# Degree count of a graph kernel: block compares over edges in pairs, every operand of step one innermost

### Which function is being tuned?

```python
xn = _layernorm(x, axis=-1)                       # x: (6250, 256)
...
loops = jnp.arange(n_nodes, dtype=es.dtype)
col = jnp.concatenate([es[1], loops])             # es[1] = dst: (100000,), sorted
ones = jnp.ones(row.shape[0], dtype=x.dtype)
deg = jax.ops.segment_sum(ones, col, num_segments=n_nodes)
dis = jnp.where(deg > 0, deg ** (-0.5), 0.0).astype(x.dtype)
```

### Which lines change?

The one-hot buffers hold the columns in pairs, with the two of a pair side by side as the innermost dimension. A constant `pairs`, built once at the start of the stage, holds each number twice, so that both inputs and the output of the compare have an innermost step of one. TensorE reads every second element of the buffers.

```diff
-    tiles, places = part.take([2, BT, NT], BF16), part.take([2, BT, P], BF16)
+    tiles, places = part.take([2, BT // 2, NT, 2], BF16), part.take([2, BT // 2, P, 2], BF16)
+    pairs = part.take([P, 2], BF16)
...
         for out, dst, width in ((tiles, c.dst_high, NT), (places, c.dst_low, P)):
-            last = v.tensor_tensor(out[:, n % 2, :, :], c.iota16[:, 0:width].unsqueeze(1).broadcast_to([P, BT, width]),
-                                   dst[:, ds((s * BLOCKS + n) * BT, BT)].unsqueeze(2).broadcast_to([P, BT, width]),
-                                   ALU.is_equal)
+            shape = [P, BT // 2, width, 2]
+            two = dst[:, ds((s * BLOCKS + n) * BT, BT)].rearrange("p (a b) -> p a b", b=2)
+            last = v.tensor_tensor(out[:, n % 2, :, :, :], pairs[:, 0:width, :].unsqueeze(1).broadcast_to(shape),
+                                   two.unsqueeze(2).broadcast_to(shape), ALU.is_equal)
         last.then_inc(hot, 1)
...
         @block.vector
         def _(v):
+            v.tensor_copy(pairs, c.iota16[:].unsqueeze(2).broadcast_to([P, P, 2])).then_inc(paired, 1)
+            v.wait_ge(paired, 1)
...
-                        last = pe.matmul(counts, tiles[:, n % 2, t, :], places[:, n % 2, t, :], start=False, stop=False,
-                                         skip_group_check=True)
+                        last = pe.matmul(counts, tiles[:, n % 2, t // 2, :, t % 2], places[:, n % 2, t // 2, :, t % 2],
+                                         start=False, stop=False, skip_group_check=True)
```

More of the change, by code:

```diff
@@ L1221, in count_degrees @@
     part.at = NBLOCKS * P + P
-    tiles, places = part.take([2, BT, NT], BF16), part.take([2, BT, P], BF16)
+    tiles, places = part.take([2, BT // 2, NT, 2], BF16), part.take([2, BT // 2, P, 2], BF16)
+    pairs = part.take([P, 2], BF16)
     xn = part.take([TS, D])
     st, mo, rstd = part.take([TS, 6]), part.take([TS, 2]), part.take([TS])
-    hot, used = c.sem("count_onehots"), c.sem("onehots_used")
+    hot, used, paired = c.sem("count_onehots"), c.sem("onehots_used"), c.sem("count_iota_paired")
     vec, root, turned, copied = c.sem("norm1_vec"), c.sem("norm1_root"), c.sem("norm1_turned"), c.sem("norm1_copied")
```

### What does the profiler show before the change?

How to read it: one execution, slowest core, us unless ns; L and a number is a source line. 1 busy time by engine, 2 the same in 40 slices (tenths; PEclk the granted TensorE clock), 3 DMA queues, 4 the chain that set the end, 5 groups by cost and what they waited for, 6 DMA issues and landing times. The chain is left out here.

```text
span 3792.8 us, 59555 instructions
## 1 busy us (share of the span) xinstructions
PE 2848.7 (75%) x19422; PEld 2053.8 (54%) x19422; DVE 2424.5 (64%) x7098; ACT 1109.3 (29%) x2236; POOL 1616.0 (43%) x1648
## 2 busy tenths in 40 slices
PE   2552488888697788865849993158999996997998
PEld 1450255555365454444738993137777774665454
DVE  6975788877344344436785557578788862887444
ACT  1211122333142010101313331235444421343554
POOL 1001476766003777751103333657777762342000
PEclk9665679999898999887869997569999997998999
DMA  5102444444103554534522332854444434111000
GB/s 147 74 29 81 147 141 136 157 151 148 45 29 131 162 163 147 164 120 149 163 80 85 96 93 92 264 171 131 126 128 127 127 97 150 50 39 43 20 25 24
DMA packets 235150, 422.27 MB, mean 111 GB/s; under 512 B 33157, under 2 KB 174649, under 8 KB 229659
## 3 DMA queue, kind: packets, MB, share of 16 engines
q0 software_dynamic: 71136, 193.95, 17.8%
q1 hardware_dynamic: 149154, 169.45, 13.3%
q10 hardware_dynamic: 14620, 55.77, 4.0%
HBM read 318.48 MB, written 100.57 MB: 110 GB/s over the span
## 5 line engine op out<-in xcount | busy, mean ns | idle before, releaser
L1156 POOL DMA_INDIRECT scr<-xn_table,src_i x476 | 453.1, 952 | 191.6 <-issue 161.4
L1156 POOL DMA_INDIRECT scr<-h_table,src_i x392 | 371.8, 948 | 326.3 <-issue 325.1
L1156 POOL DMA_INDIRECT xnT<-xn_table,src_i x392 | 375.1, 957 | 259.5 <-issue 221.9
L1001 PE MATMUL psum<-scr 128*128 128x128 f32 (+1 forms) x3472 | 354.3, 259 | 88.5 <-issue 77.7
L1001 PEld LDWEIGHTS psum<-scr 128*128 128x128 f32 (+1 forms) x3472 | 330.4, 154 | 133.0 <-issue 97.8
L1008 DVE SCALAR_TENSOR_TENSOR agg<-psum,agg 128x256 f32 (+1 forms) x196 | 95.1, 485 | 238.3 <-PE psum L995 217.0
L2659 POOL DMA_INDIRECT scr<-xn_table,scr x112 | 118.5, 1058 | 256.0 <-PE psum L2733 173.0
L3946 PE MATMUL psum<-scr 128*128 128x512 f16 (+2 forms) x1197 | 209.0, 329 | 16.5 <-ACT scr L3884 9.8
L782 ACT ACTIVATE scr<-scr,agg 128x128 f16<-128x128 f16 x510 | 186.7, 397 | 88.8 <-DVE scr L765 82.3
L634 DVE TENSOR_SCALAR scr<-iota,scr 128x128 f16<-128x128 bf16 x710 | 187.6, 275 | 36.9 <-PE psum L685 30.7
L661 ACT ACTIVATE agg<-psum 128x392 f16<-128x392 f32 x208 | 103.3, 497 | 341.2 <-PE psum L685 340.9
(11 more groups left out here) (501 smaller groups left out, 6561.4 us busy)
## 6 DMA issues: line engine op xcount, KB each, us to landing
adjacency_table<-agg ACTq DMA_DIRECT2D x13, 1568.0 KB, 6.1
scr<-adjacency_table ACTq DMA_DIRECT2D x13, 1568.0 KB, 7.6
expert_results<-scr SPq DMA_DIRECT2D x56, 256.0 KB, 3.1
scr<-xnT_table SPq DMA_DIRECT2D x98, 128.0 KB
xnT<-xnT_table SPq DMA_DIRECT2D x2, 5376.0 KB, 22.4
agg<-in_L_ffn_W SPq DMA_DIRECT2D x16, 512.0 KB, 9.3
scr<-xn_table,src_i POOLq DMA_INDIRECT x476
x_table<-scr SPq DMA_DIRECT2D x14, 512.0 KB, 3.2
```

Source lines behind the costliest of these rows:

```text
L1001: last = pe.matmul(bank[b][:, s, :], lhs, hot[:, hot_b, t, :], start=(t == 0 and n == 0), stop=(t == CT - 1 and n == pieces - 1))
L1156: g.indirect_dma_start(out=rows[:, u, t, :], out_offset=None, in_=table, in_offset=bass.IndirectOffsetOnAxis(ap=index(t), axis=0)).then_in ...
```

### What were the times without the change?

| | |
|---|---|
| time, median of 3 runs (lowest to highest) | 3805.21 us (3796.49 to 3808.24) |
| span of the profiled execution | 3792.8 us |
| mean granted TensorE clock over the span | 0.858 |
| busy: TensorE, VectorE, ScalarE, GpSimd | 75%, 64%, 29%, 43% |
| degree count, from the first compare to the last product | 56.5 to 259.1 us |
| busy with the compares of L1235 | 161.3 us in 112 instructions |

### Did it help?

The edit saved 1.7% of the run time.

The changed kernel took 3736.95 us (median of 4 runs, 3732.04 to 3742.44), against 3800.85 us (median of 4, 3795.56 to 3808.24) for the kernel before on the same chip: a ratio of 0.9832, 95% interval 0.9813 to 0.9852, or 63.9 us less. The span of the profiled execution went from 3792.8 to 3730.3 us.

The account below looks back on a forecast made before the run. The prediction took VectorE to bound the degree count: 72 us saved over 56 blocks, some 0.4 us added once for the paired constant, 19 us taken off for stalls, leaving 53 and so 3752 us, range 3733 to 3776.

Parts of the forecast that it names:

- VectorE bounds the stage: Degree count, one serial stage of seven steps, 56 to 260 us: VectorE runs almost without a gap, 27.9 us a step.
- The time per element halves: Degree-count compares: half of 1.04 ns an element, so a block loses 1.29 us and 56 blocks 72 us.
- The fixed 0.15 us of each instruction: Degree-count compares: some 0.15 us fixed, beside 1.04 ns an element, read from the two compare sizes.
- the nearest row: Profile row cited as support: one-input VectorE instruction, 784 elements in 0.57 us, against 0.97 us for a two-input 32-bit operation.
- What is given back: Degree count: VectorE, two blocks ahead, stalls at TensorE's transposes 1 to 3 us a step, longer at the middle; 19 us off.
- The strongest way to slower: Degree-count products: TensorE reads at twice the spacing, taking twice 1.69 us a block; kernel 3820 us; chance of slower 0.05.

### Why was the prediction right, and where its terms were off?

The forecast was 3752 us (3733 to 3776), and the kernel took 3736.95. The mechanism was right, and the saving of 53 us came out as 63.9. The rest of the difference is the kernel before, for which the forecast had 3805.21 us and which took 3800.85 beside the changed one.

**VectorE bounds the stage.** It held: VectorE was busy for 196.3 of the 204 us from 56 to 260 us, and with faster compares the degree count ended 56.2 us earlier, at 204.4 us of the span in place of 260.6. The change touches nothing outside this stage.

**The time per element halves.** This is the main cause. The compares went from 161.3 us (112.9 + 48.4) to 89.5 (60.8 + 28.7), 71.8 us less; the forecast was 72. The fixed 0.15 us of each instruction stayed. With the paired buffers kept but the numbers walked innermost the compares took 0.95 and 2.24 us and the kernel 1.003 of the time before. With the two inputs in pairs and only the output left in columns it took 4229.6 us. So it isn't the layout, and it isn't the inputs alone: only with both inputs and the output at a step of one was the rate doubled. That the edge number's step of zero is enough to lose it is shown by the kernel before, whose output and number constant already stepped by one. Whether a small step of the output alone, or of the constant alone, would lose it was not run. The Trainium skill, "VectorE: DVE Perf Modes", section "What auto-detection actually checks", gives a step of one on every tensor as the condition for 16-bit operands; the trace agrees, at 0.52 ns an element against 1.04.

The forecast's own support for this was weaker than it looked. It took a one-input conversion to bfloat16, 784 elements in 0.57 us, as the nearest row. The input of that conversion has 32 bits, and one with 32 bits on both sides took just as long, 1.2 us earlier in the kernel before:

```profile
45.42 0.57 DVE L511 CAST agg<-agg 128x784 int32<-128x784 f32 x1
```

So no row of before showed that 16-bit operands halve the time; the expectation came true without one.

**What is given back.** 19 us were taken off for VectorE running into TensorE's transposes with only two buffers: 1 to 3 us a step, and longer at the middle one. The waits on TensorE were 1.5 to 2.9 us a step and 6.9 at the middle one; in all they grew from 4.4 to 20.6 us, 16.2 more. With four buffers they were gone and the stage ended 17.3 us earlier still. The end of the stage took another 3.1 us: the last compare now ends 5.6 us ahead of the next stage in place of 2.5, since the stage also waits for a store of 896 KB. The store is now issued only 0.6 us before that last compare is done, in place of 1.9, and it took longer: 6.2 us from its issue to the next stage in place of 4.4, for a cause that no run isolates. Together 19.3 us: right in sum, though the store was not thought of, so that the sum comes so close is partly luck.

**What was left out.** Of the 10.9 us by which the saving was undersized, 4.3 are a step that the prediction didn't have. Seven normalising instructions of VectorE took 7.29 us in the first step because two of them, of 2.42 and 2.38 us, fell on two GpSimd fills of 2.06 us each; the earlier start after the change moved them ahead of these, and they took 2.98. With the fills held back in the kernel before, the same instructions took 2.35 us and the stage ended 5.9 us earlier in a single run, with no compare slower. In sum, 71.8 + 4.3 - 16.2 - 3.1 = 56.8 us, against 56.2 seen.

**The remaining 6.3 us** between the two profiled spans lie behind the stage, in code that is the same. From the end of the stage to the end of the program the six profiled kernels (the kernel before, the changed one and the four of the experiments) took 3524.6 to 3532.2 us, the kernel before at the top and the changed one at 3525.9; the three others with compares at the old rate or slower took 3524.6, 3525.3 and 3529.0. That is a spread without a pattern, and I count it as noise of these runs, which the interval of the ratio (56 to 71 us) allows; no run tests it further.

**The strongest way to slower**, TensorE taking twice as long over operands at twice the spacing, did not come: 14 products took 1.69 us at a granted clock of 0.50 and 1.03 at 1.00, against 1.69 and 1.00 us before. The forecast had also taken the transposes at 3.07 us; after the change the stage's granted clock was 0.79 in place of 0.72, and all 98 transposes together took 17.5 us in place of 21.0.

### What carries over to other kernels?

Where a two-input compare of 16-bit values broadcasts one value per row, putting two rows side by side innermost, with a constant that holds each number twice, is worth trying: here it halved the time per element. Change the layout of the output with it; with the inputs alone in pairs this kernel took 4229.6 us. Price the gain on the engine's busy time, then ask how far ahead the buffers let it run: here 16 of 72 us went back into waits that two more buffers removed. Look, too, at whether GpSimd works at the same time as a group whose longest instruction is several times its median.

### What did the runs show of the hardware that was not expected?

An output written in turn to two columns that lie 49 or 128 bfloat16 apart cost VectorE 4.5 ns an element (3304 ns for 686 elements and 8267 for 1792), against 1.04 for the packed output of before and 0.52 in pairs. The Trainium skill, "Advanced Engine Details and Errata", section "SBUF Cachelines", says that access to a different 16-byte line each time is penalised; the run agrees, though it can't tell a line's cost from another cause. With the output and the constant at a step of two elements an element cost 1.17 ns in place of 1.04; which of the two costs it was not run.

A one-input VectorE instruction of 128x256 in 32 bits stretched from 0.41 to as much as 2.42 us while GpSimd filled rows of 260 elements; the two-input compares under the same fills kept their 0.86 and 2.02 us.
